# Node rounds with keys ahead of the transpositions, inverse sums ahead of both value halves, and bias work ahead of the second attention

**Profiler page.** How to read it: one execution, slowest core, us unless ns; L and a number is a source line. 1 busy time by engine, 2 the same in 40 slices (tenths; PEclk the granted TensorE clock), 3 DMA queues, 4 the chain that set the end, 5 groups by cost and what they waited for, 6 DMA issues and landing times.

```text
span 266.9 us, 5873 instructions; the slowest of 8 cores (264.2 to 266.9 us)
## 1 busy us (share of the span) xinstructions
PE 243.3 (91%) x2005; PEld 189.4 (71%) x2005; DVE 198.3 (74%) x492; ACT 177.8 (67%) x507; POOL 106.6 (40%) x184
## 2 busy tenths in 40 slices
PE   2699999999999898999999989998989989898992
PEld 1267667676767576899997867876867868686771
DVE  3449779969777848986648776887787887888874
ACT  2062786777664616578849564778887889887870
POOL 4179951473303295995010000382063443617000
PEclk9979999999999999999999999999999999999997
DMA  6994000000035299500000000000000000000000
GB/s 117 237 324 104 4 1 2 0 0 1 2 108 210 74 323 285 235 2 0 2 1 0 2 2 1 2 0 2 0 4 1 2 0 4 0 4 0 2 1 22
DMA packets 2669, 13.92 MB, mean 52 GB/s; under 512 B 464, under 2 KB 816, under 8 KB 2224
## 3 DMA queue, kind: packets, MB, share of 16 engines
q1 hardware_dynamic: 2640, 13.54, 17.2%
HBM read 13.41 MB, written 0.13 MB: 51 GB/s over the span
## 4 chain that ended last, share of the span: by engine, by line
PE 65%; DVE 14%; ACT 9%; issue 6%; DMA 3%; POOL 1%; SPq 0%; POOLq 0%; DVEq 0%
PE ps L966 10%; PE ps L982 8%; PE ps L1007 6%; PE ps L746 5%; PE ps L729 4%; PE ps L718 4%; PE ps L769 3%; PE ps L865 3%; DMA cst<-in_cst 3%; ACT pq L1335 3%; DVE r_nm L1718 2%; PE ps L846 2%; DVE w L1724 2%; DVE k_st L1477 1%; DVE parts L1731 1%
## 5 line engine op out<-in xcount | busy, mean ns | idle before, releaser
L1335 ACT ACTIVATE pq<-ps,r_nm 128x256 f32<-128x256 f32 (+1 forms) x112 | 55.9, 511 | 4.5 <-DVE r_nm L1718 3.3
L1718 DVE TENSOR_REDUCE r_nm<-ps 128x2 f32<-128x512 f32 (+1 forms) x64 | 43.6, 685 | 8.9 <-PE ps L966 8.7
L966 PE MATMUL ps<-kpad,parts 128*128 128x512 f32 x128 | 45.1, 436 | 0.3 <-issue 0.2
L982 PE MATMUL ps<-cst,pq 128*128 128x128 f32 x256 | 39.4, 276 | 5.5 <-DVE w L1724 3.9
L982 PEld LDWEIGHTS ps<-cst,pq 128*128 128x128 f32 x256 | 29.3, 141 | 13.5 <-ACT pq L1335 6.5
L1219 ACT ACTIVATE pq<-ps,nm 128x508 f32<-128x508 f32 x32 | 21.9, 684 | 23.2 <-DVE nm L1538 23.1
L556 POOL TENSOR_SCALAR kpad<-k_hi 32x256 fp32r<-32x256 f32 x40 | 16.3, 407 | 35.5 <-ACT k_hi L1362 32.7
L1341 ACT COPY w<-ps 128x512 f32<-128x512 f32 x32 | 18.8, 589 | 11.9 <-PE ps L982 11.3
L1724 DVE COPY w<-ps 128x512 f32<-128x512 f32 x32 | 21.9, 684 | 2.2 <-PE ps L982 2.0
L1335 ACT ACTIVATION_READ_ACCUMULATOR pq<-ps,r_nm 128x1 f32 x112 | 23.4, 209 | 0.0
L966 PEld LDWEIGHTS ps<-kpad,parts 128*128 128x128 f32 x128 | 19.3, 189 | 3.3 <-issue 3.0
(11 more groups left out here) (250 smaller groups left out, 546.9 us busy)
## 6 DMA issues: line engine op xcount, KB each, us to landing
raw<-in_raw SPq DMA_DIRECT2D x1, 3840.0 KB, 21.4
w<-in_w1T SPq DMA_DIRECT2D x1, 2048.0 KB, 9.1
w<-in_w2T SPq DMA_DIRECT2D x1, 2048.0 KB, 10.0
probs<-in_up SPq DMA_DIRECT2D x2, 512.0 KB, 12.2
w_kvc<-in_kc SPq DMA_DIRECT2D x1, 576.0 KB, 9.5
w_qo<-in_w_qo SPq DMA_DIRECT2D x1, 512.0 KB, 14.4
cst<-in_cst SPq DMA_DIRECT2D x1, 449.0 KB, 7.9
w_kvc<-in_w_kv SPq DMA_DIRECT2D x1, 384.0 KB, 12.5
```

The lines of the kernel that those rows point to most:

```text
L966: last = mm(ps[:, score_bank(i, u), :], qs[:, g, 128 * t:128 * t + 128], all_keys(r, part, heads), start=(part == 0), stop=(part == 1))
L982: last = pe.transpose(ps[:, 2 + u % 2, 128 * n:128 * n + 128], pq[:, at % 4, 128 * n:128 * n + 128], ident)
L1335: last = a.activation(pq[:, place % 4, nk * n:nk * n + nk], ps[:, score_bank(i, u), nk * n:nk * n + nk], ACT.Exp, bias=r_nm[:, t, h:h + 1] ...
L1718: v.tensor_reduce(r_nm[:, t, 4 * g + at[0]:4 * g + at[-1] + 1], ps[:, score_bank(i, u), :].rearrange("p (n k) -> p n k", n=len(at)), AX.X, ...
```

**Old kernel.**

| | us |
|---|---|
| median of 3 runs (lowest, highest) | 269.24 (267.51, 270.06) |
| the profiled execution's own time | 268.77 |
| its span on the slowest core | 266.9 |
| TensorE busy in the span | 243.3 (91%) |
| VectorE busy | 198.3 (74%) |
| ScalarE busy | 177.8 (67%) |
| GpSimd busy | 106.6 (40%) |

**Reference program.**

```python
x = x + tanh(g_xattn[0]) * xattn0(layernorm(x), ctx, ...)   # 16 heads of 64, with low-rank updates
x = x + tanh(g_ffn[0]) * moe(layernorm(x), W1, W2, Wr)      # 8 experts, 2 of them gated in
x = x + tanh(g_xattn[1]) * xattn1(layernorm(x), ctx, ...)   # 8 heads of 16, 512 keys
x = x + tanh(g_ffn[1]) * nodes(layernorm(x), ...)

def nodes(inputs, ew, act_w, We, be, Wq, Wk, Wv, Wo, ln_g, ln_b):
    nodes, lind = {-1: inputs}, 0
    for c in range(6):
        nsrc = min(c + 1, 5)
        snode = c - nsrc
        eq, ek, ev = lind + nsrc - 1, lind, lind + nsrc // 2
        q = ew[c, 0] * (nodes[c - 1] @ We[eq] + be[eq])              # 256 x 128
        k = ew[c, 1] * (nodes[snode] @ We[ek] + be[ek])
        v = ew[c, 2] * (nodes[snode + nsrc // 2] @ We[ev] + be[ev])
        nodes[c] = act_w[c] * mha(q, k, v, Wq[c], Wk[c], Wv[c], Wo[c]) + q   # 8 heads of 16
        lind += nsrc
    return layernorm(nodes[5])
```

**Modification.** In a node round's even step, the key products of the round's node are issued first instead of last. In every step, the transposition of the inverse sums comes before both value halves instead of between them; on VectorE, `widen` (reciprocal and spreading of the sums) trades places with the copy of unit 2, and the copy of unit 0 comes ahead of the row maximum of unit 3. The copies of the three bias rows, which ScalarE made just before the first exponential, are made earlier, one by ScalarE and two by VectorE; their transpositions replace two filler products ahead of the queries, and the output-bias products replace filler around the first scores. In the second attention `widen(0)` comes two units earlier.

```diff
--- before.py
+++ after.py
@@ -146,8 +146,9 @@
 LEAD = 3
 
 
-COLUMNS_AT, OUT_BIASES_AT = 3, 6
-TAKE_COLUMNS_AT, TAKE_OUT_BIASES_AT = 5, 9
+TAKE_OUT_BIASES_AT = 5
+
+FIRST_OUT_BIASES = 2
 
 
 def with_hi(f):
@@ -342,7 +343,7 @@
             "zeroed values_zeroed kc_pads_a kc_pads_b raw_scaled q_full qt_done qs_done r_score r_max_done r_exp_done r_turned copied_even "
             "copied_odd r_wide_done r_inv_full r_inv_done "
             "pv_full ctx_done c_y_full x3_var x3_rstd x3n_ready x3T_psum node_full node_done "
-            "fw_psum fw_done b_rows_full b_rows_done fb_full f_b_done f_b_lo fo_psum f_r_done k0_full k0_hi k0_lo k1_hi k1_lo k1_pads "
+            "fw_psum fw_done b_rows_full b_rows_act b_rows_dve fb_full f_b_done f_b_lo fo_psum f_r_done k0_full k0_hi k0_lo k1_hi k1_lo k1_pads "
             "nk_full nk_hi_done nk_lo_done nk_pads_a nk_pads_b nv_full nv_done "
             "last_var last_rstd last_out"
         ).split()
@@ -373,6 +374,14 @@
 
         def made(f):
             return Z["job_full"], JOB[f] + 1
+
+        def b_row(copy, n):
+
+            row = ps[32 * n:32 * n + NODES, 5, 128:256]
+            if n == 2:
+                return copy(b_rows[n], row)
+            return copy(b_rows[n].rearrange("p (h o d) -> p h o d", o=2, d=DH1),
+                        row.rearrange("p (h d) -> p h d", d=DH1).unsqueeze(2).broadcast_to((NODES, H1, 2, DH1)))
 
         block = ctx.enter_context(nc.Block())
 
@@ -892,12 +901,21 @@
 
             def bias_columns():
 
-                pe.wait_ge(Z["b_rows_done"], 1)
+                pe.wait_ge(Z["b_rows_act"], 1)
+                pe.wait_ge(Z["b_rows_dve"], 1)
                 for n in range(3):
                     for g in range(2 if n < 2 else 1):
                         at = NODES * (2 * n + g)
                         last = pe.transpose(ps[:, 5, at:at + NODES], b_rows[n][:, 128 * g:128 * g + 128], ident[0:NODES, 0:NODES])
                 last.then_inc(Z["fb_full"], 1)
+
+            def out_bias_products(nodes_of):
+
+                pe.wait_ge(Z["f_b_done"], 1)
+                for c in nodes_of:
+                    last = mm(ps[:, 5, 32 + c:33 + c], raw[:, c, R_O:R_O + D], f_v[:, c:c + 1], start=True, stop=True)
+                if c == NODES - 1:
+                    last.then_inc(Z["fo_psum"], 1)
 
             pe.wait_ge(Z["in_w1"], 16)
             hidden(0)
@@ -917,7 +935,7 @@
             bias_rows()
             keep_busy(3, 3)
             transpose_xn(2, 2, 0)
-            keep_busy(3, 2)
+            bias_columns()
 
 
 
@@ -1084,22 +1102,14 @@
             queries(1)
             pe.wait_ge(Z["fw_done"], NODES)
             units = [(i, u) for i in range(TT) for u in range(UNITS[0])]
-            keep_busy(3, 2)
+            out_bias_products(range(FIRST_OUT_BIASES))
             for i, u in units[0:LEAD]:
                 r_scores(i, u)
-            keep_busy(3, 2)
+            out_bias_products(range(FIRST_OUT_BIASES, NODES))
             for s, (i, u) in enumerate(units):
                 turn(i, u)
                 if s + LEAD < len(units):
                     r_scores(*units[s + LEAD])
-                if s == COLUMNS_AT:
-                    bias_columns()
-                if s == OUT_BIASES_AT:
-
-                    pe.wait_ge(Z["f_b_done"], 1)
-                    for c in range(NODES):
-                        last = mm(ps[:, 5, 32 + c:33 + c], raw[:, c, R_O:R_O + D], f_v[:, c:c + 1], start=True, stop=True)
-                    last.then_inc(Z["fo_psum"], 1)
                 if u == 5:
                     r_values(i, 0)
                 if (i, u) == (1, 2):
@@ -1127,6 +1137,8 @@
 
             for i in range(TT, STEPS):
                 r, t = divmod(i, TT)
+                if t == 0 and 1 < r < NODES:
+                    node_keys(r)
                 if i > TT:
                     turn(i - 1, 2)
                 r_scores(i, 0)
@@ -1134,8 +1146,8 @@
                     turn(i - 1, 3)
                 r_scores(i, 1)
                 if i > TT:
+                    inverses(i - 1)
                     r_values(i - 1, 0)
-                    inverses(i - 1)
                     r_values(i - 1, 1)
                 if i == TT:
                     keep_busy(2, 5)
@@ -1148,8 +1160,6 @@
                     queries(i + 1)
                 turn(i, 1)
                 if t == 0:
-                    if 1 < r < NODES:
-                        node_keys(r)
                     node_values(r - 1)
             turn(STEPS - 1, 2)
             r_values(STEPS - 1, 0)
@@ -1302,6 +1312,8 @@
                     a.copy(kpad[rows, 0, :, h, :], c_k[rows, 0, h // 4, :].bitcast(F32).rearrange("p (h s) -> p h s", h=2)).then_inc(Z["kc_pads_a"], 1)
             for c in range(len(FOLD_AT), NODES):
                 fold_copy(c)
+            act.wait_ge(Z["b_rows_full"], 1)
+            b_row(a.copy, 0).then_inc(Z["b_rows_act"], 1)
             xT_copy(2, 2, 0)
 
             def q_lo_rows(i):
@@ -1365,14 +1377,6 @@
             q_lo_rows(0)
             q_lo_rows(1)
 
-            act.wait_ge(Z["b_rows_full"], 1)
-            for n in range(3):
-                row = ps[32 * n:32 * n + NODES, 5, 128:256]
-                if n < 2:
-                    a.copy(b_rows[n].rearrange("p (h o d) -> p h o d", o=2, d=DH1),
-                           row.rearrange("p (h d) -> p h d", d=DH1).unsqueeze(2).broadcast_to((NODES, H1, 2, DH1)))
-                else:
-                    a.copy(b_rows[n], row).then_inc(Z["b_rows_done"], 1)
             for i in range(TT):
                 for u in range(UNITS[0]):
                     r_exp(i, u)
@@ -1694,6 +1698,9 @@
 
             v.tensor_tensor(x2[:, :, :], xs[:, :, :], xrow[:].unsqueeze(1).broadcast_to((128, TT, D)), ALU.add)
             ln_apply(of_xs, ln_rstd[2], xn_ready[2])
+            dve.wait_ge(Z["b_rows_full"], 1)
+            b_row(v.tensor_copy, 1)
+            b_row(v.tensor_copy, 2).then_inc(Z["b_rows_dve"], 1)
 
             def q_stack(i):
 
@@ -1792,6 +1799,7 @@
                 link(v.tensor_tensor(f_r[:, 1, :], f_r[:, 1, :], f_r[:, 0, :], ALU.add))
                 v.tensor_scalar(f_rw[:], ones[:], f_r[:, 1, NODES - 1:NODES], None, ALU.mult).then_inc(Z["f_r_done"], 1)
 
+            node_biases()
             q_stack(0)
             units = [(i, u) for i in range(TT) for u in range(UNITS[0])]
             for s, (i, u) in enumerate(units):
@@ -1800,11 +1808,9 @@
                     q_stack(1)
                 if s >= 2 and s % 2 == 0:
                     copy_even(*units[s - 2])
-                if s == TAKE_COLUMNS_AT:
-                    node_biases()
                 if s == TAKE_OUT_BIASES_AT:
                     out_biases()
-                if s == len(units) - 4:
+                if s == len(units) - 6:
                     widen(0)
                 if s == len(units) - 3:
                     inverse(0)
@@ -1832,10 +1838,10 @@
             for i in range(TT, STEPS):
                 r, t = divmod(i, TT)
                 if i > TT:
-                    copy_even(i - 1, 2)
+                    widen(i - 1)
                 r_row_max(i, 0)
                 if i > TT:
-                    widen(i - 1)
+                    copy_even(i - 1, 2)
                 r_row_max(i, 1)
                 if i == TT:
                     key_lo(1)
@@ -1845,11 +1851,9 @@
                 r_row_max(i, 2)
                 if t == 1 and 1 < r < NODES:
                     key_lo(r)
-                if i == STEPS - 1:
-                    copy_even(i, 0)
+                copy_even(i, 0)
                 r_row_max(i, 3)
                 if i + 1 < STEPS:
-                    copy_even(i, 0)
                     q_stack(i + 1)
                 if t == 0:
                     value_strips(r - 1)
```

**After the run.** The kernel now needs 2.7% less time.

| | us |
|---|---|
| kernel before, median of four runs (lowest to highest) | 269.12 (267.51 to 270.06) |
| kernel after, median of four runs (lowest to highest) | 261.59 (261.21 to 262.45) |
| ratio, with its 95% interval | 0.973 (0.968 to 0.979) |
| median span of the eight cores, before / after | 265.1 / 258.4 |

The account below looks back on a forecast made before the run. TensorE was taken to carry the chain of waits almost everywhere, with VectorE and ScalarE close behind. From 269.2 us, 3.0 us (gap) and 1.0 us (bias work) came off, giving 265.2 us; predicted 265.3 us, range 263.2 to 268.2 us.

Parts of the forecast that it names:

- the one part that the prediction counted as nothing: Node rounds: the earlier inverse sums move one small transposition on TensorE; no gain was counted for them.
- The two terms that the prediction did count: 3.0 us from filling TensorE's gap in four node rounds, and 1.0 us from bias work around the second attention.
- its largest term: Node rounds: earlier copy and key products fill TensorE's 0.83 us gap in four rounds; 3.3 us, taken as 3.0 us.
- The strongest way to a slower kernel: Eleven steps: VectorE waits for the last exponential, 0.5 us each, 5.5 us against 4.0 gained; 270.7 us, no separate chance.
- 1.0 us of 1.63 us of bias work: Second attention: bias transpositions (0.40 us) and output-bias products (1.23 us) replace filler; long exponentials let only 1.0 us count.
- The hold-up ahead of it: Ahead of the second attention: bias columns may delay the first queries by some 0.3 us.

**Why the prediction fell short.**

The direction was right, the size was not: 3.9 us were forecast (269.2 to 265.3 us), 7.5 us measured (269.12 to 261.59 us), and the time lies under the range of 263.2 to 268.2 us. The main cause of the gain is the one part that the prediction counted as nothing: TensorE's transposition of the inverse sums, taken out of the middle of the value products, is worth about 3 us. Put back alone in the kernel after, on TensorE only, it made nine steps of the node rounds 66.2 us long instead of 63.9 us and the kernel 265.50 us. With what lies on either side of these nine steps (+0.3 us each) that is 3.0 us. The two terms that the prediction did count, 3.0 and 1.0 us, measured 0.5 and 1.4 us. That the forecast came as near as it did is luck: its largest term hardly paid, and two parts that it did not count, 3.0 and 1.1 us, more than made up for it.

**The gap and the key products: the place was right, the worth was wrong.** The prediction said that TensorE's wait of 0.83 us behind VectorE's copy, in each of four rounds, would turn into 3.0 us once the copy came earlier and the key products filled the gap. The wait went (3.9 us to 0.2 us), and little came of it. With the key products alone put back, nine steps took 64.4 us against 63.9 us, and the kernel 262.99 us; with keys and copy in place and the inverse sums put back, nine steps took 66.3 us against 66.6 us before. The term of 3.0 us measured 0.3 to 0.5 us. The step that failed was to take the wait for the limit because it stood in the chain. Right behind it stood a second limit. The transposition of unit 3 can start only when ScalarE is through with the exponentials of unit 3, and from the start of unit 2's score to that of unit 3's transposition 4.7 us pass in the odd step of the kernel before (a step is one tile of a round; the gap stands in the odd one), gap and all, and 4.7 us in both steps of the kernel after. Only the even step of the kernel before, where TensorE had no wait, took 4.8 us; that 0.1 us per round is what the new place of the keys could give. Start to start, from the transposition of unit 1 to that of unit 3, it was 2.5 us in an odd step both before (1.43 + 0.39 + 0.70) and with the keys in the gap (0.44 + 0.87 + 0.35 + 0.87, inverse sums put back). The key products had moved from TensorE's work into its shadow, and the waits for the exponentials grew: in the even step from score to transposition of unit 3 it was 0.56 us before and is 1.02 us after.

**The inverse sums: counted as nothing, worth the most.** The prediction said that they "move one small transposition". It is small (0.26 us). But the chain that ended last shows a step of the node rounds to be a ring: the score product of unit 2, its row maximum on VectorE, ScalarE's run from the exponentials of unit 2 to those of unit 3, the transposition of unit 3, the value products, and the score product of unit 2 in the next step, 7.07 us later in the kernel after. The transposition of the inverse sums stood in the one long part of this ring where TensorE's time counts in full: from the transposition of unit 3 over the value products to the next score of unit 2. There the value part took 1.62 us from score to score before and takes 1.34 us after. The move alone, in the kernel before, brought nine steps from 66.6 to 64.4 us and the kernel to 265.5 us (ratio 0.985), while all 3.9 us of the wait behind the copy stayed in the trace. Two things make up the 0.28 us: the transposition costs 0.11 us instead of 0.26 us, and the value products run through in 1.01 us instead of 0.57 + 0.57 us. In the trace each full-array load behind the column-tiled value products comes after 0.20 us in which no weights are loaded, and the first load of value products behind full-array work after 0.12 us; the move removes one change of shape each way per step. The Trainium skill says, in "TensorEngine Tiling (Array Packing)", section Key Properties, that changing the tiling mode, not just the tile, drains TensorE. The trace agrees as far as it goes: the idle 0.20 us and 0.12 us stand where the shape changes between 128\*32 and 128\*128, and the value products among themselves run without them; that it is a drain, no run here separates.

**VectorE's new order: the feared cost is there and costs nothing.** The strongest way to a slower kernel was that VectorE, widening the sums ahead of the first row maximum, waits for the last exponential in every step. It does: 6.0 us in eleven waits in the kernel after (175 to 250 us), the longest 0.8 us. But with VectorE's new order kept and TensorE's put back (5.5 us in ten waits), nine steps took 66.2 us, and with both put back 66.3 us. That wait is not in the ring. TensorE's new order was never run with VectorE's old one, so it stays open whether the gain needs the early sums.

**The second attention: right mechanism, undersized.** The prediction took 1.0 us of 1.63 us of bias work, on the ground that the exponentials are nearly as long as TensorE's work. With that work put back the stretch grew from 20.7 to 22.3 us: all 1.6 us comes through; TensorE carries this stretch almost without waits (0.5 us in the kernel after). The hold-up ahead of it was put at 0.3 us and measured 0.2 us. That ScalarE lost its row copies brought nothing: 0.79 us of output-bias products stand in the chain just ahead of the first transposition instead. So the bias work nets 1.4 us against the 1.0 us that was counted. A further term was not counted at all: the widening of tile 0's sums two units earlier. The waits of the kernel before have TensorE idle for 0.9 us there, on the inverse sums' transposition; put back alone, it lengthened the second attention by 1.1 us, to 21.8 us.

**The sum.** By what each part costs when put back: inverse sums 3.0, bias work 1.4, widening of tile 0 1.1, keys 0.5, together 6.0 us, against 5.9 us between the two traces from the bias rows on. The remaining 1.6 us of the measured 7.5 us is not claimed for any part: 0.8 us lies ahead of the changed code in the two traces, where cores of one kernel differ by up to 2.6 us; the slowest core before had a halved clock for 3.4 us near its start and a span of 266.9 us against a median of 265.1 us; and the interval of the ratio reaches from 5.8 to 8.7 us. The early copy of unit 0 was never tried alone; with the keys, and without the inverse sums' order, the two are worth 0.3 us in nine steps.

**What to carry to other kernels.**

Before a wait is priced, follow the ring on to the next thing that the waiting engine needs: a filled gap pays only up to the second wait behind it, and work counts only where it stands on the part of the ring that its engine owns. On that part, even a 0.1 us instruction repeated in every step deserves a count, and a whole-array instruction is best kept out of the middle of a run of column-tiled products. When a change has several parts, look through the waits for every instruction that each part moves, the small ones too.

**What the runs showed of the hardware.**

- A single 128 x 128 transposition in the middle of 32 column-tiled products cost 0.28 us of TensorE's time more than the same transposition ahead of them (1.62 against 1.34 us from score to score), more than its own 0.11 us when it follows full-array work.
- In every step read, 0.20 us passed without a weight load ahead of the full-array load behind 128\*32 products, and 0.12 us ahead of the first 128\*32 load behind full-array work.
- Nine steps are steady to 0.2 us over all eight cores of an execution, in each of the eight kernels, while the time to reach the bias rows scatters by 1.3 to 4.5 us between cores of one execution.
- Four cores of the 64 traced show a granted clock of half (1.2 GHz instead of 2.4 GHz) for 3.4 to 6.8 us shortly after the start, three for 3.4 us and one for 6.8 us. They reach the bias rows at 135.4 to 135.8 us and at 137.2 us, all other cores at 132.0 to 134.7 us. The slowest core of the kernel before is one of them.
